# Two adapter layers: tokens loaded whole, z from split parts, all P1 before all P2, half two corrected in PSUM

**Profile.** The page is one execution under the profiler, slowest core; times in us unless marked ns, Lnnn a source line. Parts: engine busy times, 40 slices in busy tenths (PEclk is TensorE's granted clock), DMA queues, the critical chain, the costliest instruction groups (busy, mean ns, idle before and its releaser), DMA issues. The chain is left out here.

```text
span 236.8 us, 3663 instructions; the slowest of 8 cores (234.3 to 236.8 us)
## 1 busy us (share of the span) xinstructions
PE 199.9 (84%) x1515; PEld 193.4 (82%) x1515; DVE 169.2 (71%) x184; ACT 87.1 (37%) x101; POOL 24.3 (10%) x35
## 2 busy tenths in 40 slices
PE   7049867999999967800998999999999999999995
PEld 4047757899999956700997999999999999999995
DVE  5204388792299755999999998979959879697111
ACT  2023264853456355333534251513505216061000
POOL 7105100000002310000401021020010000100000
PEclk9999999999999997765799999999999999999999
DMA  5999525349248691003976195760843907301001
GB/s 134 239 240 358 151 101 170 97 142 252 98 119 233 194 255 48 0 0 102 289 197 233 44 232 178 189 227 22 240 163 99 319 29 264 137 25 44 22 25 44
DMA packets 16544, 35.25 MB, mean 149 GB/s; under 512 B 1968, under 2 KB 10160, under 8 KB 16400
## 3 DMA queue, kind: packets, MB, share of 16 engines
q1 hardware_dynamic: 16240, 33.58, 47.7%
q0 software_dynamic: 288, 1.44, 2.5%
HBM read 30.82 MB, written 4.19 MB: 148 GB/s over the span
## 5 line engine op out<-in xcount | busy, mean ns | idle before, releaser
L703 PE MATMUL bank<-xa,w_ops 128*128 128x256 f32 x160 | 47.9, 299 | 7.6 <-DVE w_ops L457 5.6
L705 PE MATMUL bank<-xa,w_ops 128*128 128x256 f32 x160 | 46.7, 292 | 0.0
L707 PE MATMUL bank<-xa,w_ops 128*128 128x256 f32 x160 | 46.7, 292 | 0.0
L703 PEld LDWEIGHTS bank<-xa,w_ops 128*128 128x128 f32 x160 | 32.1, 201 | 9.5 <-DVE w_ops L457 6.9
L703 PE MATMUL bank<-xs,ops_x 128*128 128x256 f32 x80 | 23.4, 293 | 13.3 <-DVE ops_x L517 13.3
L703 PE MATMUL bank<-xs,w_ops 128*128 128x256 f32 x112 | 31.8, 284 | 1.1 <-DVE stage L538 1.1
L707 PEld LDWEIGHTS bank<-xa,w_ops 128*128 128x128 f32 x160 | 32.1, 201 | 0.0
L705 PEld LDWEIGHTS bank<-xa,w_ops 128*128 128x128 f32 x160 | 32.1, 201 | 0.1
L707 PE MATMUL bank<-xs,w_ops 128*128 128x256 f32 x112 | 31.7, 283 | 0.0
L705 PE MATMUL bank<-xs,w_ops 128*128 128x256 f32 x112 | 31.7, 283 | 0.0
L457 DVE TENSOR_TENSOR w_ops<-w_raw,w_ops 128x1024 fp32r<-128x1024 f32 x16 | 19.6, 1237 | 13.6 <-ACT w_ops L312 13.5
(11 more groups left out here) (94 smaller groups left out, 432.0 us busy)
## 6 DMA issues: line engine op xcount, KB each, us to landing
quads<-w_t SPq DMA_DIRECT2D x32, 512.0 KB, 7.9
w_raw<-w_t SPq DMA_DIRECT2D x16, 512.0 KB, 4.5
x_raw<-x_t SPq DMA_DIRECT2D x16, 256.0 KB, 6.3
out_t<-stage SPq DMA_DIRECT2D x32, 128.0 KB, 2.9
ids<-ids_in SPq DMA_DIRECT2D x1, 4.5 KB, 1.6
adp<-ba_in,rows POOLq DMA_INDIRECT x1, 9.4
adp<-a_in,rows POOLq DMA_INDIRECT x1, 10.0
ids_up<-ids_in SPq DMA_DIRECT2D x1, 2.2 KB, 12.9
```

The costliest lines, as they stand in the source:

```text
L703: nc.tensor.matmul(bank_[:, 0:H], op[:, 0, k], x_op[:, k, 0:H], start=fresh and k == 0, stop=False, skip_group_check=not fresh)
L705: nc.tensor.matmul(bank_[:, 0:H], op[:, 0, k], x_op[:, k, H:TOK], start=False, stop=False, skip_group_check=not fresh)
L707: return nc.tensor.matmul(bank_[:, 0:H], op[:, 1, k], x_op[:, k, 0:H], start=False, stop=k == KQ - 1, skip_group_check=not fresh)
```

**Old kernel.**

| what | value |
|---|---|
| median of 3 runs | 239.22 us (238.72 to 239.36) |
| the profiled execution | 238.55 us, span of its slowest core 236.8 us |
| busy PE / DVE / ACT / POOL | 199.9 / 169.2 / 87.1 / 24.3 us |
| HBM read, written | 30.82 MB, 4.19 MB |

**Computes.**

```python
x = x + (x @ B[id0].T) @ A[id0].T                      # 64 adapters, rank 16, scaling 1
low = x @ lora_a[id1].T                                # 8 adapters, rank 16
x = x + (x @ W.T + bias) + scale[id1] * (low @ lora_b[id1].T)
# x: (8, 512, 2048) f32, W: (2048, 2048)
```

**Modification.** The tokens are loaded in 8 pieces of both halves, with the loads held to about three under way. Each piece is split into `zx` (rounded and rest) and z is formed in f32r for both halves before the first product. All eight P1 come before all eight P2; the P1 of the last four P2 are put back from `u2` into PSUM by ScalarE. Half two is copied into PSUM, `up0` is accumulated onto it, and VectorE makes S3, S2 and the rest of A22 from there. The sums are formed in another way (S2 from S3, S1 = S2 + A11, S4 = A12 - S2), each with its own wait ahead of the late products. The first unit of correction is one chunk instead of two. The weights' quadrants of strip 0 are loaded after the tenth early chunk.

```diff
-EARLY = [(i, s) for half in range(2) for i in (1, 2) for s in range(FIRST * half, FIRST * (half + 1))]
+P2_ORDER = [4, 5, 6, 7, 0, 1, 2, 3]
+EARLY = [(1, s) for s in range(STRIPS)] + [(2, s) for s in P2_ORDER]
+UNITS = [(0, 1), (1, 2)] + [(k, k + 2) for k in range(2, KC, 2)]
...
+            def round_zx(n):
+                act.wait_ge(x_landed[n], 16)
+                nc.scalar.copy(zx[:, 2 * n:2 * n + 2, 0], x_raw[:, 2 * n:2 * n + 2]).then_inc(zx_rounded, 1)
+            def seed2(m):
+                k = 2 * (m // 2) + KQ * (m % 2)
...
+                nc.scalar.copy(half2_banks[m % 4][:].rearrange("p (k t) -> p k t", k=2),
+                               x_raw[:, k:k + 2, H:TOK]).then_inc(seeded2, 1)
+            def seed_p1(s):
+                act.wait_ge(c11_staged, s + 1)
+                nc.scalar.copy(banks[4 + s][:, 0:H], u2[:, s]).then_inc(p1_seeded, 1)
...
+            def rest_zx(n):
+                dve.wait_ge(zx_rounded, n + 1)
+                nc.vector.tensor_tensor(zx[:, 2 * n:2 * n + 2, 1], x_raw[:, 2 * n:2 * n + 2],
+                                        zx[:, 2 * n:2 * n + 2, 0].bitcast(F32), ALU.subtract
+                                        ).then_inc(zx_ready, 1)
...
+            def sum_half2(n):
...
+                nc.vector.tensor_tensor(to3, x_raw[:, k:k + 2, 0:H], b21, ALU.subtract).then_inc(s_summed, 1)
...
+                nc.vector.tensor_tensor(to2, b22, to3, ALU.subtract).then_inc(s_summed, 1)
...
+                nc.vector.tensor_tensor(of[:, :, H:TOK], b22, of[:, :, 0:H].bitcast(F32), ALU.subtract
+                                        ).then_inc(a22_ready, 1)
...
             rest_w(7)
-            rest_z(zc, slice(H, TOK), z_bank, 0, zc_rounded, 2, zc_ready)
-            add_x1(8)
+            sum_half2(0)
             rest_w(8)
...
+            sum_half2(3)
             rest_w(11)
+            sum_s1()
             rest_w(12)
+            sum_t(0, 0)
             rest_w(13)
+            rest_s(S2)
             rest_w(14)
+            sum_s4()
             rest_w(15)
...
+            sum_t(0, 1)
+            rest_s(S3)
+            rest_t(0, T2)
...
             for k in range(KC):
-                z_part(k, 0)
+                pe.wait_ge(zx_ready, k // 2 + 1)
+                nc.tensor.matmul(z_bank[:], down[:, k], zx[:, k, 0], start=k == 0, stop=False)
+                last = nc.tensor.matmul(z_bank[:], down[:, k], zx[:, k, 1], start=False, stop=k == KC - 1)
+            last.then_inc(z_done, 1)
```

More of the change, by code:

```diff
@@ L29 @@
 HALF = GROUPS * RANK
+LO_ROWS = 2 * RANK
 H = TOK // 2
@@ L140, in two_adapter_layers @@
         up1_landed = sem("up1_landed")
-        x_landed = [sem(f"x_landed{n}") for n in range(2 * BATCHES)]
+        x_landed = [sem(f"x_landed{n}") for n in range(BATCHES)]
         raw_landed = [sem(f"raw_landed{i}") for i in range(RAW)]
@@ L145, in two_adapter_layers @@
         quad_diagonal_added = sem("quad_diagonal_added")
[L146 removed]
+        zx_rounded = sem("zx_rounded")
+        zx_ready = sem("zx_ready")
+        down_rounded = sem("down_rounded")
         down_ready = sem("down_ready")
@@ L169, in two_adapter_layers @@
         x1_ready = sem("x1_ready")
+        seeded2 = sem("seeded2")
+        corrected2 = sem("corrected2")
+        a22_rounded = sem("a22_rounded")
+        a22_ready = sem("a22_ready")
         w_rounded = sem("w_rounded")
@@ L196, in early_diagonals, with early_bank @@
             return sum(early_diagonal(i) for i in range(j + 1))
-        def x1_operands(n):
-            return n + 1 if n < BATCHES else n + 1 - BATCHES // 2
+        def early_bank(j):
+            return banks[4 + EARLY[j][1] % FIRST]
+        S2, S3, S1, S4 = range(4)
+        S_OPERANDS = [(xs2, a22), (xs3, a21), (xs1, a11), (xs4, a12)]
         LATE = 5
         T2, T3, T1, T4, B22 = range(LATE)
-        slots = [ops_x[:, 0], ops_x[:, 1], w_ops[:, 1], w_ops[:, 2], w_ops[:, 0],
-                 ops_a12[:, 0], ops_a12[:, 1]]
+        slots = [w_ops[:, 1], w_ops[:, 2], w_ops[:, 0], ops_a12[:, 0], ops_a12[:, 1],
+                 ops_x[:, 0], ops_x[:, 1]]
         quads = [quads0, quads1]
@@ L265, in _ @@
             sp.dma_start(ids[:].rearrange("p a b -> p (a b)"), ids_in).then_inc(ids_landed, 16)
-            for n in range(BATCHES):
-                load_x(n)
-            sp.dma_start(ids_up1[:].rearrange("p a b -> p (a b)"), ids_in[HALF:P]).then_inc(ids_up1_landed, 16)
+            load_x(0)
+            load_x(1)
+            load_x(2)
+            sp.wait_ge(x_landed[0], 16)
+            load_x(3)
+            sp.wait_ge(x_landed[1], 16)
+            load_x(4)
+            sp.wait_ge(x_landed[2], 16)
+            load_x(5)
+            load_x(6)
+            load_x(7)
             load_raw(0)
             load_raw(1)
-            load_x(8)
-            load_x(9)
             load_raw(2)
[L274 to L281, removed]
+            sp.dma_start(ids_up1[:].rearrange("p a b -> p (a b)"), ids_in[HALF:P]).then_inc(ids_up1_landed, 16)
             sp.dma_start(bias_sb[:], bias_t).then_inc(bias_landed, 16)
-            for j in range(5, len(EARLY)):
+            for j in range(RAW, len(EARLY)):
                 load_raw(j)
-                if 9 <= j < 9 + FIRST:
-                    store_c11(j - 9)
-            load_quads(0)
+                if j == 10:
+                    load_quads(0)
+                if j >= 12:
+                    store_c11(j - 12)
+            for i in range(FIRST, STRIPS):
+                store_c11(i)
             load_quads(1)
-            for s in range(FIRST, 2 * FIRST):
-                store_c11(s)
             for s in range(STRIPS):
@@ L315, in round_zc @@
                 at_ = slice(half * H, (half + 1) * H)
[L316 to L328, removed]
+                act.wait_ge(z_done, 1)
@@ L347, in stage_c11, with round_x1 @@
[L347 to L351, removed]
+                nc.scalar.copy(zr[HALF:P, TOK:TOK + H], zd_sum[HALF:P]).then_inc(zd_rounded, 1)
+            def round_x1(u):
+                k, end = UNITS[u]
+                to = xa11 if u < A11_UNITS else xa12
+                act.wait_ge(x1_added, u + 1)
+                nc.scalar.copy(to[:, k % KQ:(end - 1) % KQ + 1, 0:H], x_raw[:, k:end, 0:H]
+                               ).then_inc(x1_rounded, 1)
@@ new lines, in seed2 @@
+            def seed2(m):
+                k = 2 * (m // 2) + KQ * (m % 2)
+                if m < 3:
+                    act.wait_ge(x1_added, len(UNITS))
+                elif m == 3:
+                    act.wait_ge(zr_ready, 1)
+                    act.wait_ge(zd_summed, 1)
+                else:
+                    act.wait_ge(a22_ready, m // 2 - 1)
+                nc.scalar.copy(half2_banks[m % 4][:].rearrange("p (k t) -> p k t", k=2),
+                               x_raw[:, k:k + 2, H:TOK]).then_inc(seeded2, 1)
@@ new lines, in round_a22, with save_p1, stage_c11 @@
+            def round_a22(n):
+                act.wait_ge(corrected2, 2 * n + 2)
+                nc.scalar.copy(xa22[:, 2 * n:2 * n + 2, 0:H],
+                               half2_banks[(2 * n + 1) % 4][:].rearrange("p (k t) -> p k t", k=2)
+                               ).then_inc(a22_rounded, 1)
+            def save_p1(s):
+                act.wait_ge(product_done, s + 1)
+                nc.scalar.copy(u2[:, s], early_bank(s)[:, 0:H]).then_inc(p1_saved, 1)
+            def stage_c11(i):
+                s = P2_ORDER[i]
+                act.wait_ge(c11_done, i + 1)
+                if i >= STAGE:
+                    act.wait_ge(stored[i % STAGE], 16 * (i // STAGE))
+                nc.scalar.activation(stage_of(i), banks[4 + s % FIRST][:, 0:H], ACT.Identity,
@@ L365, in round_t @@
                     act.wait_ge(t_summed, 4 * s + (2, 3, 1, 4)[i])
[L366 to L369, removed]
+                if n < len(slots):
+                    if n < 5:
+                        act.wait_ge(product_done, (14, 15, 16, 16, 16)[n])
+                    else:
+                        act.wait_ge(s_ready, 4)
                 else:
@@ L383, in _ @@
[L383 to L387, removed]
+            for n in range(4):
+                round_zx(n)
+            round_down(0)
+            round_down(1)
+            round_zx(4)
+            nc.scalar.copy(A0[:].rearrange("p k (g r) -> p k g r", r=RANK),
+                           adp[:, 1].unsqueeze(2).to_broadcast([P, KC, GROUPS, RANK])).then_inc(A0_ready, 1)
@@ L388, in _ @@
+            round_zx(5)
+            round_zx(6)
+            round_up0(0)
+            round_zx(7)
             round_w(0)
             round_zc(0)
-            for n in range(4):
-                round_x1(n)
+            round_x1(0)
+            round_x1(1)
             round_w(1)
-            round_zr(0)
+            round_x1(2)
+            round_x1(3)
             round_x1(4)
+            round_w(2)
+            round_up0(1)
+            act.wait_ge(c_done, 1)
```

(257 more changed lines are left out.)

298 lines of the change are left out of this document (116 added, 182 removed).

**Forecast.** The start of the first late product was taken to set the end, with 40 us of dense TensorE work behind it. Terms summed to -23.7 to -24.7 us, taken as -26 for shorter weight waits: 213 us, range 204 to 222.

**Effect.** The edit cost 0.97% of the run time.

The changed kernel takes 241.76 us (median of 5 runs, 240.86 to 242.16) against 239.36 us before on the same chip: ratio 1.0097, 95% interval 1.0073 to 1.012. It is about 1% slower; 213 us was forecast.

A forecast was written before the change was run, and what follows sets the result against it.

The forecast's parts named there:

- The end is set by when the first late product starts: Second stage: TensorE runs its 40 products without a hole once begun (40.00 us), so their start, about 113 us, sets the end.
- The hole of 12.3 us goes but for 2: Ahead of the late products: half two's sums move between early products, removing 12.3 us of hole less 2 kept, -10.3 us.
- z of half two leaves the middle, -7.6: Middle of the kernel: z of the second half, 17.6 us less 9.99 us of the first, goes from there, -7.6 us.
- z ends near 22 us, -6: Kernel start: z, 32 matmuls of 512 columns taking 7 to 8 us, ends near 22 us instead of 28, -6 us.
- No hole, no slow clock, -4: Around the former hole ahead of the late products: without it no slow clock before and behind it, -4 us.
- VectorE paces the second eight early products at 3.3 us, +3.2: Second eight early products: VectorE needs 3.3 us each where TensorE needs 2.9, +3.2 us.
- the strongest rival: Last nine early weights: ScalarE-VectorE hand-overs hold each 6.6 us instead of 3.3, costing 30 us, about 243 us; chance of slower 0.04.

**Why the prediction was wrong.**

The main cause that the kernel came out slower: the work that VectorE used to do ahead of the first late product was not taken away, it was moved, partly behind it. The late products start 5.1 us earlier and then take 129.2 us instead of 121.0 us. That they start only 5.1 us earlier has other causes: z ended later and not earlier, two new holes opened, and TensorE had the slow clock more often. Of the 29 us between the forecast (26 us off) and the slowest core (3.2 us more) 21 lie ahead of the first late product and 8 behind it:

| stretch of the slowest core | forecast | measured |
|---|---|---|
| to the first early product | -6 us | +3.4 us (31.65 to 35.04) |
| from there to the first late product | about -20 us | -8.5 us (81.4 to 72.9) |
| from there to the last matmul | 0 | +8.2 us (121.0 to 129.2) |

- *The end is set by when the first late product starts.* This step failed. It took the late stage as dense work whose length stays, from a window that lay far behind its beginning. In the changed kernel, when the first late product starts, VectorE still owes two rests of token sums of 2.3 us each, one weight difference and four rests of weight differences, and then, in queue order, differences for strip 1 ahead of the post (VectorE's sum over PSUM of a finished product) that TensorE needs. So TensorE waits 3.54 us ahead of the third product and 3.47 us ahead of the fifth, where it waited 1.13 us in all before, and the fifth starts 21.2 us behind the first instead of 14.4. With the two repairs described below (a load put later, a split put first) the stage still took 129.0 us (mean of the cores). With, besides, seven eighths of the rests of the sums left out and the posts put ahead of the differences, it took 124.2 us (122.0 to 125.4), against 120.9 us before the change. Either alone gave little: with the posts put ahead on top of the repairs 128.6 us, as VectorE stayed the limit, and with the rests alone left out of the changed kernel 127.3 us, as VectorE then waited for the quadrants of strip 1 (4.6 us on one core). Their loads go out once a sum's rest has freed their space, at 113.4 us instead of 108.1 us before. So VectorE's queue is shown to hold 4.8 us of the stage, of the 8.0 us (mean of the cores) that it grew; the rest stays open, and since the rests left out are work that the kernel before does too, the 4.8 us are not measured for the moved work alone. How much more buffer space would give was not tried.
- *The hole of 12.3 us goes but for 2.* The hole of 13.35 us did go, but two new ones ahead of the late stage, one of 8.0 us (early chunk 11) and one of 3.2 us (ScalarE's copy of half two into PSUM), were not in the sum. The load of chunk 11 stood behind those of four quadrants: it went out 4.0 us after its buffer was free and then took 11 us instead of 4.2. With the quadrants issued two chunks later, the wait shrank to 1.8 us and the mean span of the cores by 3.3 us, from 237.3 to 234.0 us. The Trainium skill, "DMA: Bandwidth & Descriptors", section "Queues, rings and completion order", says that SyncE has one row of rings and each DMA engine consumes its descriptors in ring order; the trace agrees, as chunk 11 landed after 11 us, against a median of 4.2 us. The hole of 3.2 us was not tested.
- *z of half two leaves the middle, -7.6.* Right: z took 17.6 us of TensorE before, 7.6 of them in the middle, and 10.4 us after, all ahead of the first product: -7.2 in all.
- *z ends near 22 us, -6.* It ended at 31.2 us, 3.2 us later than the 28.0 us of before. It started at 20.8 us, since ScalarE waited 4.26 us for token piece 3 ahead of splitting the adapter's matrices, which had landed at 14.3 us. It then ran 14 of its 32 matmuls at 0.43 us and the others at 0.23 us, so it took 10.4 us where 7 to 8 were forecast. With the matrices split first, z started at 15.5 us on the core read and still ended at 28.3 us, as ScalarE and with it VectorE then waited for the token pieces, up to 2.5 us for one. That brought 1.7 us of mean span, but nothing on the slowest cores (242.10 us).
- *No hole, no slow clock, -4.* Of the wrong sign. Five narrow holes (1.5 to 8.0 us) were each followed by a stretch at a granted clock of 0.50 to 0.54, where the kernel before had three such stretches (0.50 to 0.57): 9.7 against 4.9 us lost, +4.8. The Trainium skill, "TensorE: Matmul & The Clock Gate", section "Part 1: The HAM clock gate", says that half the clock is the default and activity releases it; the rows at 0.50 and 1.00, 1.2 and 2.4 GHz, agree.
- *VectorE paces the second eight early products at 3.3 us, +3.2.* Of the eight rests from the one at 69.89 us on, the last five start at 89.51, 92.84, 95.11, 98.45 and 101.79 us, 3.1 us apart, but TensorE did not wait for them: from 90.8 us to the late stage it ran without a hole. Its waits for such rests, apart from the 8.0 us, were 1.2 us. With the long load wait among them all eight are 4.6 us apart on average, so the strongest rival, 6.6 us for each of nine weights through the hand-overs of ScalarE and VectorE, did not come either. The time ended near its 243 us by other means.

On TensorE the two slowest cores balance: waits +5.3 us (33.9 to 39.2), z -7.2, slow clock +4.8, together +2.9, against 3.2 us that its last matmul ends later. With the two repairs (quadrants two chunks later, matrices split first) the mean span was 231.2 us against 236.3 before, and one execution took 236.92 us against 239.04 to 239.88. So the change has a gain of about 1% to 2% in it, not 11%.

**What to carry to other kernels.**

When work is moved out of a hole, follow the engine that did it, not the one that waited: if its queue is full on both sides, the start of the next stage moves and its end does not, or hardly. Read the length of the next stage from its own first round, with the new order of every queue written down beside it. A load issued early for later use stands in the same queue as one that is needed at once, and so does the wait for its space; and one long wait split into several narrow ones can cost more, through the slow clock behind each. When the time is that of the slowest core, a better mean need not show in it.

**What the runs showed of the hardware.**

In the changed kernel the stretches at about half the clock (0.50 to 0.54) lasted 2.9 to 5.6 us each and followed holes of 1.5 to 8.0 us; in the kernel before they lasted 3.0 to 4.0 us (0.50 to 0.57) and followed holes of 1.9 to 13.4 us. For the slow start of z the record of the clock shows 1.00 (20.8 to 27.0 us), though its matmuls came at 0.43 us, and at 0.23 us right behind: there the distance of the matmuls tells more than the record.
